# Attention unrolled into 16 pipelined steps, and 114-row transfers split into 112 and 2 rows

## The edit

The attention is one sequence of N = 16 steps, a quarter of a group each, without a loop and without the copies to Q and KV. On TensorE a step makes the scores of the next step, transposes the probabilities of its own, applies those of the step before and transposes that step's result. The v of the next group are transposed one quarter in each step, into the second of two buffers VS. All transposes and the projection now take turns in banks 4 and 5: `place` is the turn, and each use waits until the use two turns earlier has been moved. Bank 6 keeps only y, bank 7 only the rows of y. Each transfer of 114 partitions goes as two, of 112 and 2 rows, and the first load of h as two halves of 8 sequences, each split so.

```diff
+        def by_rows(eng, dst, src, signal):
+            for at in (slice(0, T // 16 * 16), slice(T // 16 * 16, T)):
+                eng.dma_start(dst[at], src[at]).then_inc(signal, 16)
...
-                            sp.dma_start(H[:], h_base).then_inc(h_loaded, 16)
+                            by_rows(sp, H[:, 0:2 * GB, :], h_base[:, 0:2 * GB, :], h_loaded[0])
+                    by_rows(sp, H[:, 2 * GB:, :], h_base[:, 2 * GB:, :], h_loaded[1])
...
-                    dve.wait_ge(h_loaded, 16)
                     for g in range(G):
+                        if g % 2 == 0:
+                            dve.wait_ge(h_loaded[g // 2], 32)
...
-            KV = psb("kv_T", [128, T * NH])
-            Q = psb("q_T", [128, T * NH])
...
-            VS = psb("v_rows", [T, NH, GB, 32])
+            VS = psb("v_rows", [T, 2, NH, GB, 32])
...
+            N = G * NQ
+            def uses_of_step(n):
+                g, q = divmod(n, NQ)
+                uses = [("p", n, 0), ("p", n, 1)]
+                if q == 1 and g:
+                    uses += [("ynT", g - 1, k) for k in range(KT)]
+                uses.append(("p", n, 2))
+                if g + 1 < G:
+                    uses.append(("v", g + 1, q))
+                uses.append(("p", n, 3))
+                if q == 1 and g:
+                    uses += [("proj", g - 1, j) for j in range(2)]
+                return uses
+            use = [("v", 0, q) for q in range(NQ)]
+            for n in range(N):
+                use += uses_of_step(n)
+            use += [("ynT", G - 1, k) for k in range(KT)] + [("proj", G - 1, j) for j in range(2)]
+            place = {u: i for i, u in enumerate(use)}
+            moved = {}
+            for u in use:
+                if u[0] != "proj":
+                    moved[u] = len(moved) + 1
+            def t_bank(*u):
+                return bank[4 + place[u] % 2]
...
-                    pool.tensor_copy(Q[:], QA[:, 1, :]).then_inc(qkv_copied, 1)
-                    pool.tensor_copy(KV[:], KVA[:, 1, :]).then_inc(qkv_copied, 1)
-                    with pool.Fori(2, G) as g:
-                        after(pool, s_in_psum, g * 16)
-                        pool.tensor_copy(Q[:], QA[:, bass.ds(g, 1), :].rearrange("p a n -> p (a n)")).then_inc(qkv_copied, 1)
-                        pool.tensor_copy(KV[:], KVA[:, bass.ds(g, 1), :].rearrange("p a n -> p (a n)")).then_inc(qkv_copied, 1)
...
-                    def body(g, late):
-                        for q in range(NQ):
-                            exp_scores(g, 0, q)
-                            act.wait_ge(vT_in_psum, g * NQ + q + 1)
-                            act.activation(VS[:, HQ * q:HQ * q + HQ, :, 0:HD],
-                                           bank[4 + q % 2][0:T, :].rearrange("p (h b d) -> p h b d", h=HQ, b=GB)[:, :, :, HD:2 * HD],
-                                           ACT.Copy).then_inc(v_ready, 1)
-                        if late:
+                            act.wait_ge(t_in_psum, place["ynT", g, k] + 1)
+                            act.activation(YNT[:, k, :], t_bank("ynT", g, k)[:, 0:GT], ACT.Copy).then_inc(t_moved, 1)
+                    def exp_next(n, b):
+                        if n + 1 < N:
+                            exp_scores(n + 1, b)
+                    for q in range(NQ):
+                        move_v(0, q)
+                        exp_scores(0, q)
+                    for n in range(N):
+                        g, q = divmod(n, NQ)
+                        move_probs(n, 0)
+                        exp_next(n, 0)
+                        move_probs(n, 1)
+                        exp_next(n, 1)
+                        if n:
+                            move_y(n - 1)
+                        if q == 1 and g:
                             move_normed(g - 1)
-                        for q in range(NQ):
-                            for b in range(GB):
-                                move_probs(g, q, b)
-                                if q + 1 < NQ:
-                                    exp_scores(g, q + 1, b)
-                            move_y(g, q)
-                    groups(act, body)
+                        move_probs(n, 2)
+                        exp_next(n, 2)
+                        if g + 1 < G:
+                            move_v(g + 1, q)
+                        move_probs(n, 3)
+                        exp_next(n, 3)
+                    move_y(N - 1)
                     move_normed(G - 1)
...
+                    for b in range(GB):
+                        shift_scores(0, b)
+                    for n in range(N):
+                        g, q = divmod(n, NQ)
+                        if q == 2 and g:
+                            add_to_h(g - 1)
+                        if n + 1 < N:
                             for b in range(GB):
-                                shift_scores(g, q, b)
-                            if late and q == 0:
-                                norm_y(g - 1, NQ - 1)
-                            if late and q == 1:
-                                add_to_h(g - 1)
-                        norm_y(g, 1)
-                        norm_y(g, 2)
-                    groups(dve, body)
-                    norm_y(G - 1, NQ - 1)
+                                shift_scores(n + 1, b)
+                        if n:
+                            norm_y(n - 1)
+                    norm_y(N - 1)
                     add_to_h(G - 1)
...
+                    def free_t_bank(*u):
+                        i = place[u]
+                        if i >= 2:
+                            last = use[i - 2]
+                            if last[0] == "proj":
+                                pe.wait_ge(h_added, last[1] * GB + last[2] * 2 + 2)
+                            else:
+                                pe.wait_ge(t_moved, moved[last])
+                        return t_bank(*u)
+                    def scores(n):
+                        g, q = divmod(n, NQ)
                         for b in range(GB):
-                            if q or not isinstance(g, int):
-                                pe.wait_ge(s_shifted, g * 16 + 4 * q - 3 + b)
+                            if n:
+                                pe.wait_ge(s_shifted, GB * (n - 1) + b + 1)
...
-                    def body(g, late):
-                        if late:
-                            pe.wait_ge(qkv_copied, g * 2)
-                        scores(g, 0)
-                        transpose_v(g, late)
-                        if late:
-                            y_rows(g - 1, NQ - 1)
-                        scores(g, 1)
-                        if late:
+                        for j in range(2):
+                            into = free_t_bank("proj", g, j)
+                            if j == 0:
+                                pe.wait_ge(t_moved, moved["ynT", g, KT - 1])
+                            for b in (2 * j, 2 * j + 1):
+                                for k in range(KT):
+                                    mm = pe.matmul(into[0:T, (b % 2) * C:(b % 2) * C + C], YNT[:, k, b * T:b * T + T], WP[:, k, :], start=k == 0, stop=k == KT - 1)
+                            mm.then_inc(t_in_psum, 1)
+                    scores(0)
+                    for q in range(NQ):
+                        transpose_v(0, q)
+                    for n in range(N):
+                        g, q = divmod(n, NQ)
+                        if n + 1 < N:
+                            scores(n + 1)
+                        transpose_probs(n, 0)
+                        transpose_probs(n, 1)
+                        if n:
+                            apply_probs(n - 1)
+                        if q == 1 and g:
                             transpose_y(g - 1)
-                        transpose_probs(g, 0)
-                        if late:
+                        transpose_probs(n, 2)
+                        if g + 1 < G:
+                            transpose_v(g + 1, q)
+                        if n:
+                            y_rows(n - 1)
+                        transpose_probs(n, 3)
+                        if q == 1 and g:
                             project(g - 1)
-                        scores(g, 2)
-                        apply_probs(g, 0, late)
-                        transpose_probs(g, 1)
-                        y_rows(g, 0)
-                        apply_probs(g, 1, late)
-                        scores(g, 3)
-                        for q in range(2, NQ):
-                            transpose_probs(g, q)
-                            y_rows(g, q - 1)
-                            apply_probs(g, q, late)
-                    groups(pe, body)
-                    y_rows(G - 1, NQ - 1)
+                    apply_probs(N - 1)
+                    y_rows(N - 1)
                     transpose_y(G - 1)
                     project(G - 1)
...
-                        sp.dma_start(h_rows[0:B * T, :].rearrange("(b t) c -> t b c", t=T), H[:]).then_inc(rows_stored, 16)
```

(142 more changed lines are left out.)

51 lines of the change are left out of this document (23 added, 28 removed).

## What the kernel has to compute

```python
def _L0_attn_ref(x, Wqkv, bqkv, Wproj, bproj):
    B, T, C = x.shape
    n_head = 16
    hd = C // n_head
    x_proj = x @ Wqkv + bqkv
    q = x_proj[:, :, :C].reshape(B, n_head, T, hd)
    k = x_proj[:, :, C:2 * C].reshape(B, n_head, T, hd)
    v = x_proj[:, :, 2 * C:].reshape(B, n_head, T, hd)
    att = jnp.einsum('bhtd,bhsd->bhts', q, k) * (1.0 / jnp.sqrt(jnp.float32(hd)))
    causal = jnp.tril(jnp.ones((T, T), dtype=bool))
    att = jnp.where(causal, att, jnp.float32(-jnp.inf))
    att = jax.nn.softmax(att, axis=-1)
    y = att @ v
    y = jnp.transpose(y, (0, 2, 1, 3)).reshape(B, T, C)
    return y @ Wproj + bproj
...
h = _L0_tok_ref(x, L0_tok_W, L0_tok_b, L0_tok_cls_token)
h = jnp.concatenate([h, txt], axis=1)
h = h + _L0_attn_ref(_layernorm(h, axis=-1), L0_attn_Wqkv, L0_attn_bqkv, L0_attn_Wproj, L0_attn_bproj)
h = h + _L0_ffn_ref(_layernorm(h, axis=-1), L0_ffn_W1, L0_ffn_b1, L0_ffn_W2, L0_ffn_b2, L0_ffn_Wr, L0_ffn_br)
h = h + _L1_attn_ref(_layernorm(h, axis=-1), L1_attn_qkv_w, L1_attn_temp, L1_attn_out_w, L1_attn_out_b)
h = h + _L1_ffn_ref(_layernorm(h, axis=-1), L1_ffn_weight, L1_ffn_bias, ...)
```

## Where the time went without the edit

| | |
|---|---|
| Time before, median of 3 runs | 814.89 us (803.43 to 817.11) |
| Profiled execution, its own time | 811.64 us |
| Span of the profile | 809.4 us |
| Busy TensorE / VectorE / ScalarE / GpSimd | 645.6 / 388.0 / 377.8 / 224.0 us |
| First row of the attention's scores and transposes until the last row added to h | about 97 to 251.6 us |
| Moved by DMA | 44.32 MB |

### Profiler output for the unedited kernel

One profiled execution on the slowest core, in us unless ns is written; L12 is line 12 of the kernel. 1 busy time (PEld: TensorE's weight loads), 2 busy tenths in 40 slices (PEclk: granted clock), 3 DMA queues, 4 the chain that ended last, 5 costly groups with the idle time before them and its releaser, 6 DMA issues. The chain is left out here.

```text
span 809.4 us, 15452 instructions
## 1 busy us (share of the span) xinstructions
PE 645.6 (80%) x4550; PEld 497.2 (61%) x4551; DVE 388.0 (48%) x1087; ACT 377.8 (47%) x904; POOL 224.0 (28%) x259
## 2 busy tenths in 40 slices
PE   6569897877876513999999999999269677899895
PEld 4444465666655513988999899889236455555452
DVE  0357665767655393111121122111162588489994
ACT  0034455555562142565666566466133534455542
POOL 0032100001000012334344344333240624155654
PEclk9779859999997555999999999999777597766655
DMA  7220000000002571145224522542310000000000
GB/s 205 86 82 2 1 1 2 2 1 0 0 0 70 185 234 31 26 146 145 39 39 144 143 39 34 153 133 39 75 37 1 0 0 1 2 12 17 19 22 23
DMA packets 25327, 44.32 MB, mean 55 GB/s; under 512 B 4643, under 2 KB 20731, under 8 KB 23132
## 3 DMA queue, kind: packets, MB, share of 16 engines
q1 hardware_dynamic: 18718, 34.72, 12.7%
q0 software_dynamic: 6576, 9.19, 6.7%
HBM read 33.51 MB, written 10.38 MB: 54 GB/s over the span
## 5 line engine op out<-in xcount | busy, mean ns | idle before, releaser
L947 PE MATMUL bank<-gathered_T,w 128*128 128x128 f32 x1056 | 127.4, 279 | 8.9 <-issue 7.9
L947 PEld LDWEIGHTS bank<-gathered_T,w 128*128 128x128 f32 x1056 | 125.5, 195 | 13.3 <-issue 10.1
L956 PE MATMUL bank<-w,hidden 128*128 128x256 f32 x528 | 125.0, 380 | 0.0
L895 ACT ACTIVATE hidden<-bank,b 128x128 f32<-128x128 f32 x264 | 94.9, 368 | 27.4 <-PE bank L947 11.3
L956 PEld LDWEIGHTS bank<-w,hidden 128*128 128x128 f32 x528 | 95.2, 190 | 10.3
L920 DVE TENSOR_TENSOR expert_out<-bank,b 128x256 f32<-128x256 f32 x33 | 14.0, 425 | 153.0 <-PE bank L956 122.3
L856 POOL DMA_INDIRECT h_rows<-weighted,scatter_tokens x34 | 54.3, 1597 | 37.3 <-DVE weighted L922 36.3
L382 DVE TENSOR_REDUCE row_max<-bank 114x4 f32<-114x456 f32 x64 | 40.0, 625 | 28.0 <-PE bank L437 28.0
L895 ACT ACT_TABLE_LOAD x33 | 42.3, 1283 | 21.9 <-issue 19.2
L341 ACT ACTIVATE probs<-probs 114x456 f32<-114x456 f32 x64 | 37.4, 585 | 22.5 <-DVE probs L386 22.4
L463 PE MATMUL bank<-identity,probs 114*114 114x114 f32 x256 | 39.4, 299 | 8.1 <-ACT probs_T L346 8.1
(11 more groups left out here) (226 smaller groups left out, 1150.3 us busy)
## 6 DMA issues: line engine op xcount, KB each, us to landing
w<-in_w SPq DMA_DIRECT2D x16, 1024.0 KB, 7.1
patches_T<-in_patches SPq DMA_DIRECT2D x3, 768.0 KB, 21.3
x_rows<-moe_rows SPq DMA_DIRECT2D x1, 1881.0 KB
h<-in_h_base SPq DMA_DIRECT2D x1, 1824.0 KB
h_rows<-h SPq DMA_DIRECT2D x1, 1824.0 KB
h<-h_rows SPq DMA_DIRECT2D x4, 456.0 KB
out<-out_tile SPq DMA_DIRECT2D x16, 114.0 KB
b<-in_b SPq DMA_DIRECT2D x8, 128.0 KB, 7.6
```

The costliest lines, as they stand in the source:

```text
L895: act.activation(HB[:, i, :], bank[i % 4][:, at:at + 128], ACT.Gelu, bias=B1[:, s, i:i + 1]).then_inc(hid_ready, 1)
L947: mm = pe.matmul(bank[i % 4][:, at:at + 128], W1[:, s, k, i * 128:i * 128 + 128], GXT[:, k, :], start=k == 0, stop=k == KT - 1)
L956: mm = pe.matmul(bank[5][:, 0:C], HB[:, i, :], W2[:, s, i, :], start=i == 0, stop=i == HT - 1)
```

## On the chip

New time over old: 0.9645, so faster.

The changed kernel takes 779.43 us (median of 10 runs, 776.91 to 787.08) against 809.81 us for the kernel before (10 runs, 803.43 to 817.77). The ratio is 0.9645, with a 95% interval of 0.9598 to 0.9692. The profiled execution of after has a span of 778.5 us, against 809.4 us. Of all runs told here one, of the kernel with two halves of 114 rows (790.97 us), fell in a slower state of the chip and is left out of the comparisons.

A forecast was written before the change was run, and what follows sets the result against it. It took TensorE to bound the attention, and waits for loads of h to cost time elsewhere. Terms of 8, 7 and 19 us sum to 34 us, from 812 us to 778; it predicted 779 us, range 762 to 798 us.

The forecast's parts named there:

- the start: Embedding: first addition waits for h until 28.68 us; better-spread 112-row load, half of h enough to begin; 8 us less.
- the reload of h: Behind the experts: TensorE idle 18.08 us, load needs 9 us, first group need not wait for the rest; 7 us less.
- the attention: About 97 to 251.6 us: unrolled order cuts TensorE's idle time; 136 us against 155, 19 us less.
- TensorE bounds it: Attention: TensorE is busy for 130 of 160 us, VectorE for 102, ScalarE for 87.
- its floor at 6.9 us: Attention step: 5.0 us of VectorE instructions plus about 1.9 us of scores; it can't go below 6.9 us.
- took 8.0 all the same: Attention: sixteen steps of 8.0 us assumed, with TensorE's own work about 7.5 us a step.
- The pieces outside these steps: Attention: 8 us of ends beside the sixteen steps; ramp and end of the last group named among idle pieces that stay.
- the granted clock of 0.70 at the start I leave as it is: Clock of 0.70 at the start, assumed unchanged by the edit; no gain counted.
- removes waits, not work: Attention: the unrolled order can win only TensorE's 30 us of idle time, less the pieces that stay.
- What was set at zero: Other stores lie beside expert weights or index work, and the final store is short: 0 us.
- The other side: Attention: TensorE at its lower clock throughout, shared banks; stage about 195 us, kernel near 835 us; chance of slower 0.05.

## Looking back

### Why the prediction was right, and where its steps were not

The forecast was 779 us, and 779.43 us were measured. The direction held, but that the total came so close is in part luck. A gain of 34 us was forecast, from 811.64 us, the time of the one profiled execution; the medians differ by 30.4 us, from 809.81. In the profiles the start gave 1.4 us more than forecast and the second attention 2.8 us that nobody had forecast, while the reload of h gave 4.0 us less and the attention 3.4 us less.

**The main cause.** The largest part of the 30.9 us between the two profiles is the attention, 155.4 to 139.8 us, and its main cause is the border between two groups. The old loop made the scores of a new group only behind the last use of the old one. VectorE then went 7.25 to 8.5 us from its last subtraction to the next maximum; it is 2.1 us now. From the first score matmul of the old group's last step to that of the new group's first step the three borders took 11.82, 13.05 and 11.89 us before and 6.68, 6.89 and 6.89 us in after, which is 16.3 us less. With just those first scores of a group put back behind the old group's last transposes in the changed kernel, the attention took 154.0 us again, and the kernel 795.23 us, at a ratio of 0.9812 to before instead of 0.9645.

**The start: 8 us forecast, 9.4 measured.** The reading was right that the first addition waited for the load of h and that half of h is enough. The third group of the embedding's matmuls waits for its patches and for the first four additions, which free its banks. The profile names the patches, but the additions fit: it began 0.14 us after their end at 30.60 us in before, at 24.15 us with two unsplit halves of h, and at 19.30 us in another run with the changed kernel's transfers. With the two halves kept but not split by rows, the stage ended at 39.9 us, so the halves give 7.3 us of it. The 2.1 us left for the rows are not clear of the spread, as with both the stage ended anywhere from 33.5 to 38.9 us.

**The reload of h: 7 us forecast, 3.0 measured.** This term was mis-sized. The step that failed was to set the whole of TensorE's 18.08 us of idle time against the load's 9. The timeline of before around the reload:

```profile
573.40 1.59 POOL L856 DMA_INDIRECT h_rows<-weighted,scatter_tokens  x1 [1.01 <-DVE weighted L922]
577.32 6.72 SPq L841 DMA_DIRECT2D h<-h_rows  x4
...
584.59 0.75 DVE L1102 BATCH_NORM_STATS2 ln_stats<-h 114x6 f32<-114x256 f32 x2 [11.72 <-PEq L826]
```

And of after:

```profile
548.37 1.59 POOL L883 DMA_INDIRECT h_rows<-weighted,scatter_tokens  x1 [1.03 <-DVE weighted L949]
552.22 2.99 SPq L59 DMA_DIRECT2D h<-h_rows  x8
...
555.95 1.40 DVE L1129 BATCH_NORM_STATS2 ln_stats<-h 114x6 f32<-114x256 f32 x4 [8.12 <-PEq L853]
```

The first 3.9 us belong to the last scatter in both, and the last 5.1 (now 5.8) to VectorE's statistics and normalization of the first rows, which didn't get shorter. Only the 6.7 us in which the four loads were issued shrank, to 3.0.

**The attention: 19 us forecast, 15.6 measured.** Three things in it were wrong. "TensorE bounds it" did not hold for a common one of the new order's 16 steps: with VectorE's row maximum shortened from 625 to 183 ns and TensorE's instructions unchanged, the stage fell to 126.2 us. The alternation of scores and softmax bounds a step; the forecast had its floor at 6.9 us, took 8.0 all the same, and 12 of the 15 intervals from scores to scores are 6.4 to 6.9 us (mean 6.66). The pieces outside these steps were forecast at 8 us for the whole stage; in fact three intervals of 10.9 to 11.7 us hold the projection of the group before, and the two ends take 25.5 us. Sixteen steps at the mean would be 107 us where 128 were forecast, and 33 us are left where 8 were: two errors of over 20 us that nearly cancel. And "the granted clock of 0.70 at the start I leave as it is", with "removes waits, not work", failed: the clock of the stage went from 0.90 to 0.98, and with it 9.4 us of TensorE's busy time, where idle time lost only 6.2.

How much of this is the clock alone, and how much the order? Two of the old borders ran at clock 1.00. These are their windows in before (length, busy us of PE, PEld, DVE, ACT and POOL with instructions, granted clock, DMA share, GB/s):

```profile
123.34:135.16 11.82, 8.89 (x142) 6.76 (x141) 6.06 (x12) 7.24 (x14) 0.00 (x0) 1.00 0.00 1
194.93:206.82 11.89, 8.88 (x142) 6.75 (x141) 6.06 (x12) 7.25 (x14) 3.36 (x2) 1.00 0.00 0
```

And this is the first border in after:

```profile
107.36:114.04 6.68, 5.94 (x94) 4.45 (x93) 5.38 (x11) 4.76 (x11) 0.00 (x0) 1.00 0.01 2
```

So about 5 us at each border are the order's at an unchanged clock. With the first scores put back, the three borders took 3.9 us more each, again at 1.00, and the lower clock came in the steps behind them. The other twelve intervals changed little in sum, from 95.2 to 93.8 us, but that hides two shifts. The first three lost 5.7 us, most of it clock: they ran near 0.50 in before, and with the old order and the new transfers they took 20.7 us against before's 25.1. The three with the projection grew from 8.8 us to 10.9 to 11.7, so the new order gives back 2 to 3 us of each border's gain there.

At nearly the same clock, the old order without its loop took 150.9 us (0.94) and the new order 140.4 us (0.95): about 10.5 us are the order's in all. The other 5 us are clock and, for at most about a microsecond, the loop. The new order itself took 136.9 us in a profile that stayed at 1.00.

The Trainium skill says on its page "TensorE: Matmul & The Clock Gate", section "What's actually happening", that this clock is set by how busy TensorE has recently been and has two states. The traces agree on the direction: with the first scores of a group put back behind the old group's last transposes, waits of 1.44 and 0.88 us came ahead of six microseconds at 0.51, and steady steps of 6.67 us ran at 1.00.

**What was set at zero.** The second attention lost 2.8 us with no change to it, 77.56 to 74.74 us, and its TensorE was busy for as much less (60.86 to 58.01 us) at a granted clock of 0.77 instead of 0.74. Router, experts and the gated layer moved by 0.6 us at most, as forecast. So a few microseconds of such a stage's difference can be clock alone. What in one execution puts the clock up or down in these stages was not tested.

**The other side** that was feared was a lower clock through the whole attention, because each transpose now waits for a shared bank. It went the opposite way: 0.98.

### What to carry to other kernels

At the border of a loop's bodies, ask which engine runs out of work: making the next group's scores ahead of the old group's last uses was worth about 5 us at each of three borders here, and undoing it at these three points made the stage 14.2 us longer again. An idle interval ahead of one engine is not yet the price of the transfer in it; cut it first into the work ahead of the transfer (here the last scatter), the issue, and the work behind. And where idle time shrinks on TensorE, count its busy time at the new clock too, since the same 1568 matmuls took 125.9 us at 0.90 and 113.5 us at 1.00 (the changed kernel with whole 114-row halves).

### What the runs showed of the hardware

A 114-row transfer kept under half of the DMA engines busy. The reload of h in before, three microseconds of it (the last three columns are granted clock, DMA share and GB/s):

```profile
580.00:583.00 3.00, 0.00 (x0) 0.00 (x0) 0.00 (x0) 0.00 (x0) 0.00 (x0) 0.50 0.41 144
```

And two of after, with 112 and 2 rows:

```profile
556.00:558.00 2.00, 0.00 (x0) 0.00 (x0) 1.74 (x8) 1.40 (x2) 0.00 (x0) 0.50 0.98 235
```

The share went from 0.41 to 0.98 and the rate from 144 to 235 GB/s. Issuing twice as many transfers also took less time, 2.99 us for eight against 6.72 us for four; the other six profiles gave 2.99 to 3.04 us for eight and 6.68 us for four. The Trainium skill's page "DMA: Bandwidth & Descriptors", section "Why a DMA increments its semaphore by 16 and not by 1", says that a transfer is spread over the largest number of engines up to 16 that divides the slowest dimension of both its sides. By that rule an estimate for 114 rows is 6 of 16 engines, or 0.375, and for 112 rows all 16; the shares of 0.41 and 0.98 bear this out. In the reload this was worth 3.0 us, as the scatter ahead of the loads and VectorE's work behind them stayed.

The granted clock also fell without a long idle stretch: in before at 165 us, where the longest wait of TensorE in the ten microseconds ahead was 1.51 us, while the 2.35 us of idle time ahead of the first scores were followed by a clock near 0.50 in before and by 1.00 in after. Some 2.3 us of idle time stand there in all eight profiles, and the four mask matmuls behind it took 0.95 to 1.06 us in five of them and 1.59 to 1.74 us in three, with the old and the new order among both. What decides between the two was not found.
